# Second sequence's rows normalised by ScalarE and transposed between the values' products; its first scores issued beside the last norm of the first sequence

**Profiler page.** How to read it: one execution, slowest core, us unless ns; L and a number is a source line. 1 busy time by engine, 2 the same in 40 slices (tenths; PEclk the granted TensorE clock), 3 DMA queues, 4 the chain that set the end, 5 groups by cost and what they waited for, 6 DMA issues and landing times.

```text
span 1203.7 us, 22223 instructions
## 1 busy us (share of the span) xinstructions
PE 1019.4 (85%) x6976; PEld 617.7 (51%) x6976; DVE 703.1 (58%) x1581; ACT 585.5 (49%) x1337; POOL 534.4 (44%) x470
## 2 busy tenths in 40 slices
PE   7899999997899799999999879787988609989840
PEld 4355555553554355455555535434545408878730
DVE  7755675658350656655575423665668726666648
ACT  1555655654451356565655541466555206656520
POOL 3544764455170067444764200002034765777750
PEclk9899999998899899999999999899989758999975
DMA  6012112120110220221111131070011756656427
GB/s 218 23 55 60 44 44 67 45 67 23 46 43 26 70 68 23 67 62 49 58 31 54 46 120 30 1 317 1 1 37 50 302 183 179 186 168 184 124 96 272
DMA packets 80391, 106.54 MB, mean 89 GB/s; under 512 B 12779, under 2 KB 70969, under 8 KB 79680
## 3 DMA queue, kind: packets, MB, share of 16 engines
q1 hardware_dynamic: 68800, 86.44, 22.3%
q0 software_dynamic: 9216, 17.08, 4.0%
q10 hardware_dynamic: 2304, 2.10, 0.5%
HBM read 84.19 MB, written 46.01 MB: 108 GB/s over the span
## 4 chain that ended last, share of the span: by engine, by line
PE 62%; DVE 15%; issue 7%; ACT 6%; DMA 5%; POOL 5%; SPq 1%; DVEq 0%; POOLq 0%; ACTq 0%
PE scores L590 12%; PE bank L628 10%; PE bank L613 8%; PE bank L556 5%; PE bank L550 4%; PE scores L762 4%; DMA yg<-ysb,dest 4%; DVE nmax L1385 3%; DVE x L1857 3%; POOL xs L515 3%; PE scores L594 2%; PE scores L1025 2%; PE bank L824 2%; PE scores L1015 2%; POOL yg L537 2%
## 5 line engine op out<-in xcount | busy, mean ns | idle before, releaser
L476 POOL TENSOR_TENSOR qk<-t 32x512 f32<-32x512 f32 x248 | 314.9, 1270 | 327.8 <-DVE t L1379 286.4
L1058 ACT ACTIVATE pt<-bank 128x512 f32<-128x512 f32 (+3 forms) x320 | 148.2, 505 | 196.7 <-PE bank L613 196.3
L1385 DVE TENSOR_REDUCE nmax<-scores 128x1 f32<-128x128 f32 (+7 forms) x256 | 183.3, 753 | 94.2 <-PE scores L594 92.1
L1050 ACT ACTIVATE probs<-scores,nmax 128x128 f32<-128x128 f32 (+7 forms) x256 | 188.1, 743 | 77.1 <-DVE nmax L1385 73.0
L613 PE MATMUL bank<-ident,probs 128*128 128x128 f32 x1152 | 167.0, 277 | 16.6 <-DVE pt L1392 9.9
L590 PE MATMUL scores<-qk 64*64 64x512 f32 (+3 forms) x1536 | 157.8, 511 | 25.9 <-ACT probs L1050 16.9
L613 PEld LDWEIGHTS bank<-ident,probs 128*128 128x128 f32 x1152 | 128.4, 141 | 59.4 <-issue 31.1
L537 POOL DMA_INDIRECT yg<-ysb,dest x128 | 126.3, 987 | 48.8 <-DVE ysb L1843 24.7
L628 PE MATMUL bank<-pt,v 128*64 128x512 f32 (+3 forms) x768 | 132.2, 494 | 0.5 <-ACT pt L1058 0.5
L550 PE MATMUL bank<-xT,wbuf 128*128 128x512 f32 x256 | 120.2, 593 | 0.8 <-ACT xT L1070 0.8
L628 PEld LDWEIGHTS bank<-pt,v 128*64 128x64 f32 x768 | 52.7, 138 | 76.0 <-issue 67.4
(11 more groups left out here) (242 smaller groups left out, 1387.0 us busy)
## 6 DMA issues: line engine op xcount, KB each, us to landing
xs<-in_blank SPq DMA_DIRECT2D x16, 1056.0 KB, 6.5
x<-xs SPq DMA_DIRECT2D x128, 132.0 KB, 2.2
inv_b<-inv SPq DMA_DIRECT2D x64, 128.0 KB, 3.0
vals<-yg SPq DMA_DIRECT2D x16, 512.0 KB, 10.2
wbuf<-in_wqkv SPq DMA_DIRECT2D x16, 384.0 KB, 3.5
xb<-in_x SPq DMA_DIRECT2D x2, 1024.0 KB, 7.1
inv<-rsT SPq DMA_DIRECT2D x128, 1.0 KB
x<-xb SPq DMA_DIRECT2D x2, 1024.0 KB, 4.5
```

The costliest lines, as they stand in the source:

```text
L476: pool.tensor_tensor(qk[at:at + 32, u, PARTS[j] // 2, cols], t1[rows, j % 2], t2[rows, j % 2], ALU.add).then_inc(s_rot, 1)
L1050: act.activation(probs[:, n % PROBS, 0:(k + 1) * P], scores_of(k, hh), ACT.Exp, bias=nmax[:, n:n + 1], accum_out=rs[:, n:n + 1]).then_inc( ...
L1058: act.activation(turned(k, hh, c, n), turned_bank(idx, n), ACT.Copy).then_inc(s_ev["act"], 1)
L1385: dve.tensor_reduce(nmax[:, n:n + 1], scores_of(k, hh), axis=AX, op=ALU.max, negate=True).then_inc(s_mx, 1)
```

**Old kernel.**

| | us |
|---|---|
| median of 3 runs | 1208.54 (1205.76 to 1209.06) |
| the profiled execution's own time | 1205.49 |
| its span | 1203.7 |
| TensorE busy (matmuls) | 1019.4 (85%) |
| VectorE busy | 703.1 (58%) |
| ScalarE busy | 585.5 (49%) |
| GpSimd busy | 534.4 (44%) |
| mean granted TensorE clock | 0.932 |

**Computes.**

```python
def layernorm(x): return (x - mean(x)) / sqrt(var(x) + 1e-5)

def attn(x, W_qkv, W_o1, W_o2, gamma):          # 16 heads of 64, causal, rotary
    q, k, v = split(x @ W_qkv)                  # 1024 x 1024 each
    q, k = rope(q), rope(k)
    p = softmax(where(causal, -max, q @ k.T * 64 ** -0.5))
    out = relu((p @ v).merge_heads() @ W_o1) @ W_o2
    return layernorm(out) * gamma

x = x + attn(layernorm(x))
x = x + cross_attn(layernorm(x), ctx, mask)     # 16 heads of 16, 77 keys
x = x + moe(layernorm(x))                       # 64 experts, top 4, sigmoid gates
```

**Modification.**

`pairs` runs fewer pairs of the first sequence in its hardware loop (four instead of six) and writes four out. The statistics of the second sequence's rows move on DVE from pair 6 to the end of pair 5. ACT normalises the rows with scale and bias, in three parts between its exponentials. The four groups of x transposes move from one place before projection 4 to between the values' products of pair 6 (three) and into the start of pair 7 (one), and their evictions alternate between DVE and ACT. At the end of the first sequence the first row maxima of the second stand before `o2_rows(1)`; PE no longer waits for `s_x1` but for the normalised rows (`s_nrm`) before the first use of `pj`. The product with gamma and the sum with x of the second half are POOL's, and ACT waits for them before it evicts into `pt` tile 4.

```diff
@@ -189,6 +189,7 @@
         s_ev = {"dve": sem("s_evv"), "act": sem("s_eva")}
         s_rsi = sem("s_rsi"); s_rsT = sem("s_rsT"); s_kept = sem("s_kept"); s_inv = sem("s_inv"); s_pv = sem("s_pv"); s_ot = sem("s_ot")
         s_h1 = sem("s_h1"); s_h1a = sem("s_h1a"); s_o2 = sem("s_o2")
+        s_nx = sem("s_nx"); s_nrm = sem("s_nrm"); s_gam = sem("s_gam")
         s_x1 = sem("s_x1"); s_st = sem("s_st")
@@ -313,12 +314,19 @@
             again = b < BATCH - 1
-            with eng.Fori(0, PAIRS // 2 - 1) as it:
+            single = 4 if again else 2
+            with eng.Fori(0, (PAIRS - single) // 2) as it:
                 for u in range(2):
                     body(it * 2 + (b * PAIRS + u), it * 2 + u, it * 2 + (u + 2), u, it + b * (PAIRS // 2), True, True, False)
-            for u in range(2):
-                pair = PAIRS - 2 + u
-                body(b * PAIRS + pair, pair, u, u, b * (PAIRS // 2) + PAIRS // 2 - 1, u == 0 or again, again, u == 1)
+            for pair in range(PAIRS - single, PAIRS):
+                body(b * PAIRS + pair, pair, (pair + 2) % PAIRS, pair % 2, b * (PAIRS // 2) + pair // 2,
+                     pair < PAIRS - 1 or again, pair < PAIRS - 2 or again, pair == PAIRS - 1)
+        def pair_is(b, pair, back):
+            return b < BATCH - 1 and isinstance(pair, int) and pair == PAIRS - back
+        NEXT_X = ((0, "dve"), (2, "act"), (1, "dve"), (3, "act"))
         def last_ln(b, h):
@@ -490,6 +498,14 @@
                         pool.wait_ge(s_rot, (PB + 2) * (4 * MOVES) - 2 * MOVES)
                         scale_wq(PB + 2, u, use + 1)
                 pairs(pool, b, body)
+                if b < BATCH - 1:
+                    pool.wait_ge(s_wo, 16 * 3)
+                    pool.wait_ge(s_xr, 16 * (b + 1))
+                    pool.wait_ge(s_nrm, b + 1)
+                    half = slice(4, 8)
+                    pool.tensor_tensor(on[:, half], on[:, half], gamma[:, :].unsqueeze(1).to_broadcast([P, 4, DIM]), ALU.mult).then_inc(s_gam, 1)
+                    pool.wait_ge(s_gam, b + 1)
+                    pool.tensor_tensor(xb[:, half, :], xb[:, half, :], on[:, half], ALU.add).then_inc(s_x1, 1)
@@ -690,24 +706,31 @@
                         last = pe.matmul(ps[2 + m][:], wx[:, 0, kt, P * m:P * (m + 1)], xT1[:, kt, :], start=kt == 0, stop=kt == KT - 1)
                     last.then_inc(s_q2, 1)
-            def next_x(b, c):
-                if c == 0:
+            def next_x(PB, b, at):
+                if at == 0:
                     pe.wait_ge(s_xn, b + 3)
+                    pe.wait_ge(s_v, (PB + 2) * 2)
                 else:
-                    pe.wait_ge(s_xtv if c <= 2 else s_xta, 2 * (b + 1) + (c if c <= 2 else c - 2))
-                x_transposes(b + 1, c, pj)
+                    pe.wait_ge(s_xtv if at % 2 else s_xta, 2 * (b + 1) + (at + 1) // 2)
+                x_transposes(b + 1, NEXT_X[at][0], pj)
             for b in range(BATCH):
                 def body(PB, pair, pair2, u, use, nxt, nxt2, first):
                     seq = b + 1 if first else b
-                    turn = nxt2 and isinstance(pair, int) and not first and b < BATCH - 1
+                    turn = pair_is(b, pair, 2)
                     scores(PB, u, 2)
                     transposes(PB, 0, 0)
                     transposes(PB, 0, 1)
+                    if first and nxt:
+                        next_x(PB - 1, b, 3)
                     scores(PB, u, 3)
                     transposes(PB, 1, 0)
                     transposes(PB, 1, 1)
+                    if b:
+                        pe.wait_ge(s_nrm, b)
+                    if first and nxt:
+                        pe.wait_ge(s_xta, 2 * (b + 1) + 2)
                     if nxt:
                         proj(PB + 1, 1 - u, 0, seq)
                     transposes(PB, 3, 0)
@@ -730,11 +753,6 @@
                     transposes(PB, 5, 0)
                     scores(PB, u, 7)
                     transposes(PB, 6, 0)
-                    if turn:
-                        pe.wait_ge(s_rope, (PB + 1) * 4 + 4)
-                        for c in range(4):
-                            next_x(b, c)
-                        pe.wait_ge(s_xta, 2 * (b + 1) + 2)
                     if nxt:
                         proj(PB + 1, 1 - u, 4, seq)
                     transposes(PB, 7, 0)
@@ -746,8 +764,14 @@
                     transposes(PB, 7, 1)
                     if nxt and not first:
                         scores(PB + 1, 1 - u, 1)
+                    if turn:
+                        next_x(PB, b, 0)
                     values(PB, u, 1, range(0, 4))
+                    if turn:
+                        next_x(PB, b, 1)
                     values(PB, u, 1, range(4, 8))
+                    if turn:
+                        next_x(PB, b, 2)
                 for k in range(2):
                     scores(b * PAIRS, 0, k, b > 0)
                 pairs(pe, b, body)
@@ -789,9 +813,6 @@
                 if ahead:
                     pe.wait_ge(s_qd, KT)
                 outputs(1)
-                if b < BATCH - 1:
-                    pe.wait_ge(s_x1, b + 1)
             def head_scores(U):
@@ -1061,9 +1082,17 @@
                 act.wait_ge(s_pj, PT * 6 + j + 1)
                 act.activation(v[:, u, 4 * (j - 4):4 * (j - 3), :], bank.rearrange("p (t d) -> p t d", t=4), ACT.Copy).then_inc(s_v, 1)
-            def x_T(b, c, bank):
-                act.wait_ge(s_xt, b * 4 + c + 1)
-                act.activation(xT[:, b, 1, HALF * (c % 2):HALF * (c % 2 + 1)], bank, ACT.Copy).then_inc(s_xta, 1)
+            def x_T(b, at):
+                c = NEXT_X[at][0]
+                act.wait_ge(s_xt, b * 4 + at + 1)
+                act.activation(xT[:, b, 1, HALF * (c % 2):HALF * (c % 2 + 1)], pj[:], ACT.Copy).then_inc(s_xta, 1)
+            def x_normalised(b, tiles):
+                act.wait_ge(s_nx, b + 1)
+                for i in tiles:
+                    last = act.activation(xn[:, i, :], xn[:, i, :], ACT.Identity, bias=veps[:, i:i + 1], scale=rstd[:, i:i + 1])
+                if tiles.stop == TT:
+                    last.then_inc(s_xn, 1)
             def first_x_T(h):
                 act.wait_ge(s_xt, 2 * h + 2)
@@ -1084,9 +1113,11 @@
             act.sem_inc(s_ev["act"], EVAC_BASE)
             for b in range(BATCH):
                 def body(PB, pair, pair2, u, use, nxt, nxt2, first):
-                    turn = nxt2 and isinstance(pair, int) and not first and b < BATCH - 1
+                    turn = pair_is(b, pair, 2)
                     evac(PB, 0, 0, 0)
                     evac(PB, 0, 1, 0)
+                    if first and nxt:
+                        x_T(b + 1, 3)
                     exp_of(PB, 2, 0)
                     exp_of(PB, 2, 1)
                     exp_of(PB, 3, 0)
@@ -1101,25 +1132,32 @@
                     evac(PB, 3, 1, 0)
                     exp_of(PB, 5, 0)
                     exp_of(PB, 5, 1)
+                    if b:
+                        act.wait_ge(s_x1, b)
                     evac(PB, 4, 1, 0)
                     evac(PB, 4, 1, 4)
 ...
                     evac(PB, 4, 0, 4)
                     evac(PB, 5, 1, 0)
+                    if turn:
+                        x_normalised(b, range(0, 3))
                     exp_of(PB, 6, 0)
                     exp_of(PB, 6, 1)
                     evac(PB, 5, 0, 0)
                     evac(PB, 5, 0, 4)
+                    if turn:
+                        x_normalised(b, range(3, 6))
                     evac(PB, 6, 0, 0)
                     exp_of(PB, 7, 0)
-                    if turn:
-                        x_T(b + 1, 2, pj[:])
-                        x_T(b + 1, 3, pj[:])
                     if nxt:
                         v_out(PB + 1, 1 - u, 4)
                     exp_of(PB, 7, 1)
+                    if turn:
+                        x_normalised(b, range(6, 8))
                     evac(PB, 7, 0, 0)
                     evac(PB, 7, 0, 4)
+                    if turn:
+                        v_out(PB + 1, 1 - u, 5)
                     evac(PB, 6, 1, 0)
                     evac(PB, 6, 1, 4)
                     evac(PB, 7, 1, 0)
@@ -1127,11 +1165,13 @@
                     if nxt and not first:
                         exp_of(PB + 1, 0, 0)
                         exp_of(PB + 1, 0, 1)
-                    if nxt:
+                    if nxt and not turn:
                         v_out(PB + 1, 1 - u, 5)
                     if nxt and not first:
                         exp_of(PB + 1, 1, 0)
                         exp_of(PB + 1, 1, 1)
+                    if turn:
+                        x_T(b + 1, 1)
                 for k in range(2):
                     exps(b * PAIRS, k, b > 0)
                 pairs(act, b, body)
@@ -1355,14 +1395,10 @@
                 dve.wait_ge(s_std, k)
                 link(dve.reciprocal(rstd[:], std[:]))
-            def x_normalised():
-                for i in range(TT):
```

(52 more changed lines are left out.)

**Forecast.** TensorE was taken to set the pace in both stretches. 13 us at the turning pair plus 5.5 at the boundary gave 18.5 us, all ahead of waiting work, and so 1190 us, range 1184 to 1199.

**Effect.**

| | before | after |
|---|---|---|
| median of 4 runs, us | 1207.72 (1205.76 to 1209.06) | 1194.86 (1191.91 to 1195.76) |
| the profiled execution's own time | 1205.49 | 1195.76 |
| its span | 1203.7 | 1193.9 |

A forecast was written before the change was run, and what follows sets the result against it.

The forecast's parts named there:

- The clock and the rate of TensorE in the ordinary pair set the pace: Ordinary pair of heads: 38.40 us between scores for tile 2; TensorE busy 39.91 of 40.50 us of such work.
- Thirteen of the 19 us of the turning pair go, six stay: Pair before the last of the first sequence: 19.0 us longer than ordinary through a VectorE chain; 13 us taken off.
- 2.5 us for the square root with its table loads: Turning pair: square root stays at 2.5 us, with a table load of 1.28 us on each side.
- 2 us of transposes: Turning pair: about 2 us of transposes stay after they move between the values' products.
- 1.5 us of ScalarE coming late: Turning pair: 1.5 us stay because ScalarE comes late.
- ScalarE has room for the normalising: Turning pair's normalising goes to ScalarE, which is busy only 22.31 of 40.50 us in ordinary work.
- The slower outcome that the forecast named: ScalarE's normalising before exponentials stalls both engines longer than VectorE did, clock lower behind: 1213 us; slower by over 0.3%, 0.02.
- Five us at the boundary, and 0.5 for a better clock: Sequence boundary: tile 2's row maxima at about 407 instead of 412, 5 us; 0.5 us for a clock dipping less.

The follow-up runs named there:

- the first part alone: Changed kernel with the sequence boundary put back as it was before, GpSimd's two instructions also removed: 1197.78 us, ratio 0.9911.
- the second alone: Kernel before the change with only the boundary edits and GpSimd's part added: 1204.31 us, ratio 0.9967.
- the kernel that copies instead: Changed kernel with ScalarE copying the second sequence's variances in the turning pair instead of taking their square root, so no table load there: 1190.80 us, ratio 0.9859.

**Why the prediction was right, with a gain 5.6 us too large.**

The forecast was 1190 us (1184 to 1199), from 13 us in the pair that turns to the second sequence and 5.5 us at the boundary between the sequences, 18.5 us in all; the medians gave 12.9.

**The cause of the gain.** The kernel went from 1207.7 to 1194.9 us because TensorE waits less in two places. The pair that turns to the second sequence took 47.68 us instead of 57.36, with TensorE idle for 4.87 us instead of 11.43 and at a mean clock of 0.93 instead of 0.88. The stretch over the sequence boundary, from the last output products to the second sequence's first projection of values, took 35.17 us instead of 39.99, with 4.03 us idle instead of 8.34. With the first part alone the kernel took 1197.8 us, with the second alone 1204.3, against 1207.6 without either. The largest single piece is where the transposes of x stand: with them back in one place, through one bank with an eviction between any two, the same kernel took 1201.9 us and its turning pair 54.15 us.

**"The clock and the rate of TensorE in the ordinary pair set the pace": right.** The pair that took up the statistics is 38.36 us long, against 38.40. The statistics there (263.64 to 267.46) cost nothing, since they run while TensorE multiplies with the values (262.93 to 268.67).

**"Thirteen of the 19 us of the turning pair go, six stay": the term that was mis-sized.** The pair is 9.7 us shorter and gives 0.4 back in the next pair, for the fourth group of transposes: 9.2 us. Against an ordinary pair 9.3 us stay in it, 9.8 with that group, not 6. The forecast's parts were nearly right: 2.5 us for the square root with its table loads (2.80 us by the kernel that copies instead), 2 us of transposes (1.62 in the pair and 0.44 behind it), 1.5 us of ScalarE coming late (1.6: of TensorE's 4.87 us idle 0.50 are ordinary and 2.80 are the loads'). What failed was to give those waits their own time only. Behind the loads, where TensorE had been busy for 2.36 of 5.30 us, its clock fell to 0.50 for 6 us, and scores and values took 2.76 us more; about 0.6 us of the 9.3 have no name. Without the square root the clock stayed at 1.00 there, the pair took 42.01 us and the kernel 1190.8 us, at a ratio of 0.9859 to before instead of 0.9891. That is 3.9 us by the ratios, not the pair's 5.67: part was lost again at the boundary, where the clock was lower in that trace.

The load's 1.28 us agree with the Trainium skill, "ScalarE: Activation LUTs", section "What ACT_TABLE_LOAD costs", which gives about 1283 ns. The same section adds a drain of about 1380 ns and so 2.66 us for a switch. An estimate by that page's figure is 5.3 us for the two switches here; the trace shows 2.80 us for both, from the start of the first load (276.42) to the end of the second (279.22), and the measurement decides.

**"ScalarE has room for the normalising": true by its busy share, and yet no gain.** The forecast moved the normalising to ScalarE because that engine is busy for only 22.31 of 40.50 us. With the eight instructions on VectorE again, behind the row maxima of tile 5, the kernel took 1190.9 us, and the turning pair was 1.2 us shorter even when the clock is taken out. In ScalarE's stream each part stands before exponentials for which TensorE waits (1.12 us before the scores of tile 7, 0.46 us before transposes of tile 7). On VectorE, TensorE waited 0.15 and 0.63 us instead. So the saving credited to this move isn't ScalarE's. The transposes' place gives 6.5 of the pair's 9.7 us; the other 3.2 us belong to VectorE's work. In the trace before, TensorE waited 2.84 us behind the statistics and 0.83 us behind the normalising, which then stood ahead of the row maxima of tile 5; both waits are gone. By these waits most of the 3.2 us are the statistics', but neither part was run alone. The slower outcome that the forecast named, in which ScalarE's stalls are longer than VectorE's were and the clock falls behind each, had this mechanism but not its size.

**"Five us at the boundary, and 0.5 for a better clock": 4.3 and 0.5.** TensorE's wait went from 7.83 to 3.52 us, and the row maxima of tile 2 start at 397.75 in place of 412.07, of which 8.85 us are the lead from the turning pair: they come 5.5 us earlier at the boundary, as forecast. At the first projection of values 4.8 us of this are left: 4.3 us less idle time, and 0.5 us less busy time for the same matmuls. The clock still dips (0.57 in the 4 us behind the wait, where it was 0.50). That the 0.5 us for it came true is partly luck: TensorE's busy time in this stretch differs by more from kernel to kernel with the same boundary (30.91 to 32.30 us). GpSimd's two instructions took 4.7 us and ended at 402.2, before its rotation at 404.7, as forecast. They aren't needed for the gain, though: with both on VectorE the kernel's time was no different (1194.3 us, 0.9879 to before), and its stretch was 0.4 us longer.

Taking the terms together, 13 + 5.5 should have been 9.2 + 4.8 = 14.0 us; the trace shows 13.7 at the first value projection of the second sequence, since the turning pair of this execution starts 0.4 us later (268.67 against 268.29), and the medians show 12.9.

**What to carry to other kernels.**

- Transposes that share one bank with their evictions should stand apart, each in front of a long product that needs neither the bank nor the evicting engine; four in a row cost 6.5 us here, 1.8 of them by the lower clock in the projection behind them.
- A free engine by busy share isn't a free place in its order: look at what stands behind the new instructions and who waits for it. Eight instructions of 128 by 256 cost 1.2 us more on ScalarE, at 55% busy, than on VectorE, and statistics of 3.5 us cost nothing on VectorE beside a product of 5.7 us.
- For every wait of TensorE that stays, add the work behind it at the lower clock as a term of its own, as a range that starts at zero: 3.0 us of waiting cost 2.8 us more in one trace and nothing in another.

**What the runs showed of the hardware.**

The same short wait doesn't always lower TensorE's clock. The stretch around the two table loads is the same in five of the kernels here: 3.01 us of idle before the scores of tile 5. In three of them (the change, the one with the old boundary, the one with the transposes back) these scores took 2.84 us, with the clock at 0.50 over the 6 us from there; with the gamma product on VectorE they took 1.61 us and the pair 46.41; with the normalising on VectorE they took 1.52 us at 1.00. Up to this point the engines run the same work in all five. What differs is the time at which it comes, by up to 1.6 us (267.08 to 268.67 for the pair's start). What decides it isn't shown.

The same is seen in the cross-attention, which the change doesn't touch. Its first product with the values, 32 matmuls, in the trace after:

```profile
796.99 6.99 PE bank L864 x32
```

and in the trace with the normalising on VectorE:

```profile
791.39 3.57 PE bank L864 x32
```

The clock was 0.50 over the first and 1.00 over the second. It takes 3.57 us in the trace of before, too (at 810.42), and without the square root; in the other four it takes 6.98 or 6.99. This 3.4 us is most of the 3.6 us that the profiled execution after loses on the way from the cross-attention to the end (13.4 us of lead there, 9.8 at the end). That is one reason to judge such a change by the medians and by the stretches that it touches, and not by the difference of two spans.
